# An adaLN feed-forward kernel: factor 1-d*d moved into the exponent of exp(k), two results moved from VectorE to ScalarE and GpSimd, and a new order of h tiles

**Trace summary.** How to read it: one execution, slowest core, us unless ns; L and a number is a source line. 1 busy time by engine, 2 the same in 40 slices (tenths; PEclk the granted TensorE clock), 3 DMA queues, 4 the chain that set the end, 5 groups by cost and what they waited for, 6 DMA issues and landing times.

```text
span 68.0 us, 890 instructions
## 1 busy us (share of the span) xinstructions
PE 45.4 (67%) x284; PEld 39.6 (58%) x284; DVE 57.2 (84%) x90; ACT 51.1 (75%) x85; POOL 16.6 (24%) x21
## 2 busy tenths in 40 slices
PE   0030000009999196999999599999999699998600
PEld 0020000006788195887799488789998499987300
DVE  0029999999898999999999999999999795899900
ACT  3448579999998999976999999499799961944000
POOL 3002000000000004999000699910004200490000
PEclk9999999999999999999999999999999999999999
DMA  0698998999998000000000040000400000000062
GB/s 0 201 179 221 386 406 346 411 298 359 356 366 330 4 10 0 0 0 0 0 5 0 5 164 0 0 0 0 154 0 0 0 0 10 0 0 0 10 228 90
DMA packets 2887, 7.71 MB, mean 113 GB/s; under 512 B 448, under 2 KB 704, under 8 KB 2880
## 3 DMA queue, kind: packets, MB, share of 16 engines
q1 hardware_dynamic: 2592, 7.34, 31.2%
q10 hardware_dynamic: 288, 0.27, 1.2%
HBM read 4.34 MB, written 1.05 MB: 79 GB/s over the span
## 4 chain that ended last, share of the span: by engine, by line
DVE 62%; issue 10%; PE 8%; ACT 7%; DMA 5%; POOL 2%; DVEq 1%
DVE ek L374 13%; DVE fwd L368 12%; DVE hdn L427 9%; DMA chan<-chan_in 5%; PE gu L552 5%; DVE y_hi L409 4%; DVE res L450 4%; PE gu L535 3%; DVE bonus L392 3%; DVE prod L412 3%; DVE h_lo L436 2%; DVE den L389 2%; DVE rest L415 2%; DVE bonus L399 2%; ACT fwd L258 2%
## 5 line engine op out<-in xcount | busy, mean ns | idle before, releaser
L569 PE MATMUL dn<-hdn,wd 128*128 128x256 f32 (+1 forms) x64 | 14.9, 386 | 1.5 <-DVE hdn L427 1.5
L569 PEld LDWEIGHTS dn<-hdn,wd 128*128 128x128 f32 (+1 forms) x64 | 11.7, 189 | 4.0 <-DVE hdn L427 1.0
L552 PE MATMUL gu<-y_hi,wgu_hi 128*128 128x256 f32 x84 | 11.7, 295 | 0.5 <-DVE y_hi L409 0.5
L278 ACT ACTIVATE sg<-gu,gu_scale 128x256 f32<-128x256 f32 (+1 forms) x24 | 9.9, 471 | 2.7 <-PE gu L552 2.7
L552 PEld LDWEIGHTS gu<-y_hi,wgu_hi 128*128 128x128 f32 x84 | 10.8, 197 | 1.8 <-DVE y_hi L409 0.9
L427 DVE SCALAR_TENSOR_TENSOR hdn<-gu,gu_scale,sg 128x256 f32<-128x256 f32 (+1 forms) x24 | 10.5, 475 | 1.1 <-ACT sg L278 1.0
L552 PE MATMUL gu<-y_lo,wgu_hi 128*128 128x256 f32 x88 | 11.1, 282 | 0.0
L535 PE MATMUL gu<-y_hi,wgu 128*128 128x256 f32 x8 | 4.1, 671 | 10.3 <-DVE y_hi L409 10.3
L552 PEld LDWEIGHTS gu<-y_lo,wgu_hi 128*128 128x128 f32 x88 | 10.7, 188 | 0.0
L374 DVE TENSOR_TENSOR_SCAN ek<-dk,fwd 128x1028 f32<-128x1028 f32 (+1 forms) x5 | 9.3, 1865 | 0.3 <-ACT fwd L258 0.3
L368 DVE TENSOR_TENSOR_SCAN fwd<-dk,ek 128x1028 f32<-128x1028 f32 (+1 forms) x5 | 9.4, 1872 | 0.2
(11 more groups left out here) (61 smaller groups left out, 68.9 us busy)
## 6 DMA issues: line engine op xcount, KB each, us to landing
wgu<-wgu_in SPq DMA_DIRECT2D x2, 704.0 KB, 8.7
wgu_hi<-wgu SPq DMA_DIRECT2D x2, 704.0 KB, 4.8
k<-k_in SPq DMA_DIRECT2D x4, 256.0 KB, 5.3
x<-x_in SPq DMA_DIRECT2D x4, 256.0 KB, 6.5
wd<-wd_in SPq DMA_DIRECT2D x1, 768.0 KB, 6.2
wd_hi<-wd SPq DMA_DIRECT2D x1, 768.0 KB, 4.0
out<-res SPq DMA_DIRECT2D x2, 256.0 KB, 2.4
out<-res ACTq DMA_DIRECT2D x1, 256.0 KB, 2.9
```

The source lines that it names most:

```text
L278: nc.scalar.activation(sg[0:rows, j], gu[j][0:rows, 0], ACT.Silu, scale=gu_scale[0:rows, b, j:j + 1]).then_inc(sg_s, 1)
L552: last = nc.tensor.matmul(gu[j][:, s], w_gu[:, c, 2 * j + s], as_read(part[:, b % 2, c]), start=first and s == 0 and c == 0, stop=final an ...
L569: last = nc.tensor.matmul(dn[:, c], wd[0:rows, j, c * P:(c + 1) * P], hdn[0:rows, b % 2, j], start=j == 0 and c == 0, stop=j == NF and c = ...
```

**Old kernel.**

- median of 3 runs: 70.26 us (70.02 to 70.46)
- the profiled execution: 69.83 us, its span 68.0 us
- VectorE (DVE) busy: 57.2 us, 84% of the span
- ScalarE (ACT) busy: 51.1 us, 75%
- TensorE (PE) busy: 45.4 us, 67%
- GpSimd (POOL) busy: 16.6 us, 24%
- chain that ended last: VectorE 62%, issue 10%, TensorE 8%, ScalarE 7%

**Task.**

```python
# r = x, k = v = fside, (4, 256, 256); w, u (256,); time_emb = cond (4, 64)
tf = sigmoid(sum(time_emb, -1))
decay = exp(-exp(w)) * (0.5 + 0.5 * tf)
ek = exp(minimum(k, 30.0)); ekv = ek * v
# scans over the 256 positions, forward and backward:
a = a * decay + ekv_t;  b = b * decay + ek_t
euk = exp(minimum(u + k, 30.0))
num = nf + nb - ekv + euk * v
den = df + db - ek + euk
y = sigmoid(r) * (num / maximum(den, 1e-8)) * (0.8 + 0.2 * tf)
g = (y @ gate_w.T) * gate_s;  u2 = (y @ up_w.T) * up_s     # 256 -> 704
out = x + ((silu(g) * u2) @ down_w.T) * down_s              # 704 -> 256
```

**Change tried.** The factor 1-d*d is no longer multiplied onto the forward sums of batches 1 to 3. ScalarE takes ln(1-d*d) once, and it enters exp(k) as a bias, by halves of 256 columns, since it differs by channel group. As the last step of a row must then be scaled otherwise, GpSimd writes the last decay of each row (`row_ends`) as d/sqrt(1-d*d). The backward scan waits for the forward scan alone. The results of batches 0 and 1 are made by ScalarE (dn times down_s into `down_scaled`) and GpSimd (plus x) in place of VectorE. The clamp of k of batch 3 goes to GpSimd. The six h tiles of batch 0 stand ahead of the numerator, the gating and the next forward scan of batch 1. Tanh is taken behind the silus, and the last stores are spread otherwise over the two queues. The diff leaves out declarations of tiles and semaphores.

```diff
@@ -63,12 +65,19 @@
 
         ones = sb("ones", [P, P])
         guard = sb("guard", [P, 1])
+        gain_guard = sb("gain_guard", [P, 1])
 
         tf = sb("tf", [P, 2, B])
         ew = sb("ew", [P, HC])
         dw = sb("dw", [P, HC])
         decay4 = sb("decay4", [P, HC, B])
         gain = sb("gain", [P, 2, HC, B])
+
+
+
+        log_gain = sb("log_gain", [P, HC, B])
+        root = sb("root", [P, HC, B])
+        edge4 = sb("edge4", [P, HC, B])
         gu_scale = sb("gu_scale", [P, B, 2 * NJ])
         wsum = sb("wsum", [P, 1 + HC])
         wjunk = sb("wjunk", [P, 1 + HC, max(NJ * H, (2 * NF + 1) * P)], BF16)
@@ -170,11 +184,12 @@
             sp.wait_ge(wd_s, 16)
             sp.dma_start(wd_hi[:, :, :].bitcast(F32), wd[:, :, :]).then_inc(wd_hi_s, 16)
             for b in range(B - 2):
-                sp.wait_ge(res_s, HC * (b + 1))
+                sp.wait_ge(res_p, b + 1)
                 sp.dma_start(out[:, b], res[:, b % 2]).then_inc(out_s[b % 2], 16)
-            for c in range(HC):
-                sp.wait_ge(res_s, HC * (B - 1) + c + 1)
-                sp.dma_start(out[:, B - 1, c], res[:, (B - 1) % 2, c]).then_inc(out_last_s, 16)
+            sp.wait_ge(res_s, HC)
+            sp.dma_start(out[:, B - 2], res[:, B % 2]).then_inc(out_s[B % 2], 16)
+            sp.wait_ge(res_s, HC + 1)
+            sp.dma_start(out[:, B - 1, 0], res[:, (B - 1) % 2, 0]).then_inc(out_last_s, 16)
             sp.wait_ge(out_s[0], 16 * (B // 2))
             sp.wait_ge(out_s[1], 16 * (B // 2 - 1))
             sp.wait_ge(out_last_s, 16 * HC)
@@ -185,16 +200,27 @@
             nc.gpsimd.memset(dk[:, :, 0::SEG], 0.0).then_inc(zeros_s, 1)
             nc.gpsimd.memset(ek[:, :, :, :, T:SEG], 0.0).then_inc(zeros_s, 1)
             nc.gpsimd.memset(guard[:, :], LN_GUARD).then_inc(guard_s, 1)
+            nc.gpsimd.memset(gain_guard[:, :], GAIN_GUARD).then_inc(guard_s, 1)
 
             def weigh_values(b):
-                pool.wait_ge(ek_s, HC + b)
+                pool.wait_ge(ek_s, HC * (b + 1))
                 nc.gpsimd.tensor_tensor(ek[:, b, :, 1, 0:T], ek[:, b, :, 0, 0:T], k[:, b],
                                         ALU.mult).then_inc(ekv_s, 1)
+
+            def row_ends(b):
+                nc.gpsimd.tensor_scalar(
+                    dk[:, b, 1:2 * ROW + 1].rearrange("p (c s t) -> p c s t", c=HC, s=2)[:, :, :, T - 1],
+                    edge4[:, :, b:b + 1].broadcast_to([P, HC, 2]), 0.25, 1.0, ALU.mult, ALU.mult).then_inc(ends_s, 1)
 
             def gated(b):
                 pool.wait_ge(num_s, b + 1)
                 pool.wait_ge(gate_s, b - 1)
                 nc.gpsimd.tensor_tensor(bonus[:, b % 2], bonus[:, b % 2], th[:, b], ALU.mult).then_inc(gated_s, 1)
+
+            def result(b):
+                pool.wait_ge(x_in_s[b], 16)
+                pool.wait_ge(dscaled_s, HC * (b + 1))
+                nc.gpsimd.tensor_tensor(res[:, b % 2], down_scaled[:, :, :], x[:, b], ALU.add).then_inc(res_p, 1)
 
             def bonuses(b):
                 pool.wait_ge(euk_s, HC * (b + 1))
@@ -205,14 +231,20 @@
 
             pool.wait_ge(scal_v, 1)
             nc.gpsimd.tensor_scalar(gain[:, 0], decay4[:, :, :], -0.0625, -0.25, ALU.mult, ALU.add).then_inc(gain_s, 1)
+            pool.wait_ge(root_s, 1)
+            nc.gpsimd.tensor_tensor(edge4[:, :, :], root[:, :, :], decay4[:, :, :], ALU.mult).then_inc(edge_s, 1)
+            pool.wait_ge(edge_s, 1)
+            for b in range(1, B):
+                row_ends(b)
+            pool.wait_ge(k_in_s[B - 1], 16)
+            nc.gpsimd.tensor_scalar(kc[:, B - 1], k[:, B - 1], 30.0, 30.0, ALU.min, ALU.min).then_inc(kc_last_s, 1)
             for b in range(2, B):
                 pool.wait_ge(sg_s, NJ * (b - 2) + 1)
-                if b == 2:
-                    pool.wait_ge(gated_s, b)
-                else:
-                    gated(b - 1)
+                if b == 3:
+                    gated(2)
                 weigh_values(b)
                 bonuses(b)
+                result(b - 2)
             gated(B - 1)
             for j in range(ON_POOL):
                 pool.wait_ge(hdn_s, NJ * (B - 1) + j + 1)
@@ -229,8 +261,13 @@
                 nc.scalar.activation(ek[:, 0, c, 0, 0:T], kc[:, 0, c], ACT.Exp).then_inc(ek_s, 1)
 
             def exp_k(b):
-                act.wait_ge(kc_s, HC + b)
-                nc.scalar.activation(ek[:, b, :, 0, 0:T], kc[:, b], ACT.Exp).then_inc(ek_s, 1)
+                if b == B - 1:
+                    act.wait_ge(kc_last_s, 1)
+                else:
+                    act.wait_ge(kc_s, HC + b)
+                for c in range(HC):
+                    nc.scalar.activation(ek[:, b, c, 0, 0:T], kc[:, b, c], ACT.Exp,
+                                         bias=log_gain[:, c, b:b + 1]).then_inc(ek_s, 1)
 
             def exp_uk(b):
                 for c in range(HC):
@@ -240,14 +277,15 @@
             def tanhs(b):
                 act.wait_ge(x_in_s[b], 16)
                 nc.scalar.activation(th[:, b], x[:, b], ACT.Tanh, scale=0.5).then_inc(th_s, 1)
-                if b >= 2:
-                    act.wait_ge(th_s, b + 1)
-                    nc.scalar.activation(th[:, b], th[:, b], ACT.Identity, bias=ones[:, 0:1]).then_inc(gate_s, 1)
+
+            def gate(b):
+                act.wait_ge(th_s, b + 1)
+                nc.scalar.activation(th[:, b], th[:, b], ACT.Identity, bias=ones[:, 0:1]).then_inc(gate_s, 1)
 
             def decays(b):
                 nc.scalar.activation(
-                    dk[:, b, 1:2 * ROW + 1].rearrange("p (c s t) -> p c s t", c=HC, s=2)[:, :, :, 0:T],
-                    decay4[:, :, b:b + 1].unsqueeze(3).broadcast_to([P, HC, 2, T]), ACT.Copy,
+                    dk[:, b, 1:2 * ROW + 1].rearrange("p (c s t) -> p c s t", c=HC, s=2)[:, :, :, 0:T - 1],
+                    decay4[:, :, b:b + 1].unsqueeze(3).broadcast_to([P, HC, 2, T - 1]), ACT.Copy,
                     scale=0.25).then_inc(dk_s, 1)
 
             def scale_forward(b, c):
@@ -260,7 +298,7 @@
 
             def reciprocals(b):
                 if b == 0:
-                    act.wait_ge(guard_s, 1)
+                    act.wait_ge(guard_s, 2)
                 act.wait_ge(den_s, b + 1)
                 nc.scalar.activation(lnd[:, b % 2], den[:, b % 2], ACT.Ln, bias=guard[:, 0:1]).then_inc(ln_s, 1)
                 act.wait_ge(ln_s, b + 1)
@@ -282,6 +320,13 @@
                 rows = P if j < NF else TAIL
                 act.wait_ge(hdn_s, NJ * b + j + 1)
                 nc.scalar.activation(h_hi[0:rows, SPLIT.index(b), j], hdn[0:rows, b % 2, j], ACT.Copy).then_inc(hhi_a, 1)
+
+            def scale_down(b):
+                act.wait_ge(dn_s, b + 1)
+                if b >= 1:
+                    act.wait_ge(res_p, b)
+                for c in range(HC):
+                    nc.scalar.activation(down_scaled[:, c], dn[:, c], ACT.Copy, scale=col(C_DS + c)).then_inc(dscaled_s, 1)
 
             def weight_lows(weights, landed, n):
                 act.wait_ge(landed, 16)
@@ -309,6 +354,9 @@
             act.preload_act_table_set("natural_log_exp_and_others")
             weight_lows(wgu[:, 0], wgu_s[0], 0)
             reciprocals(0)
+            nc.scalar.activation(log_gain[:, :, :], gain[:, 1], ACT.Ln, bias=gain_guard[:, 0:1]).then_inc(lgain_s, 1)
+            act.wait_ge(lgain_s, 1)
+            nc.scalar.activation(root[:, :, :], log_gain[:, :, :], ACT.Exp, scale=-0.5).then_inc(root_s, 1)
             exp_k(1)
             weight_lows(wgu[:, 1], wgu_s[1], 1)
             decays(1)
@@ -316,23 +364,25 @@
             exp_k(2)
             exp_uk(2)
             decays(2)
-            scale_forward(1, 0)
-            scale_forward(1, 1)
             weight_lows(wd, wd_s, HC)
             act.preload_act_table_set("silu_and_others")
             for b in range(1, B):
-                tanhs(b)
                 for j in range(NJ):
                     silu(b - 1, j)
+                if b == 1:
+                    tanhs(1)
+                if b + 1 < B:
+                    tanhs(b + 1)
                 act.preload_act_table_set("natural_log_exp_and_others")
                 reciprocals(b)
                 if b + 1 < B:
-                    scale_forward(b + 1, 0)
-                    scale_forward(b + 1, 1)
+                    gate(b + 1)
                 if b == 1:
                     exp_k(3)
                     exp_uk(3)
                     decays(3)
+                if b < B - 1:
+                    scale_down(b - 1)
                 act.preload_act_table_set("silu_and_others")
             for j in range(WHOLE, NJ):
                 h_lead(B - 2, j)
@@ -340,8 +390,8 @@
                 silu(B - 1, j)
             for j in range(ON_POOL, NJ):
                 h_lead(B - 1, j)
-            act.wait_ge(res_s, HC * (B - 1))
-            act.dma_start(out[:, B - 2], res[:, B % 2]).then_inc(out_s[B % 2], 16)
+            act.wait_ge(res_s, 2 * HC)
```

(60 more changed lines are left out.)

**Effect.** The edit cost 0.62% of the run time.

| | before | changed |
|---|---|---|
| median of 13 runs | 70.33 us (69.95 to 70.55) | 70.66 us (70.25 to 70.91) |
| ratio to before | | 1.0062, 95% interval 1.0041 to 1.0084 |
| profiled execution, span | 69.83 us, 68.0 us | 70.63 us, 68.8 us |
| VectorE busy | 57.2 us in 90 instructions | 57.4 us in 85 instructions |
| GpSimd busy | 16.6 us | 26.1 us |

The kernel became slower by 0.33 us (medians), or 0.6%. Medians are compared and not the profiled executions: in the profile of the changed kernel y_hi of batch 3 comes 0.30 us later, and a further 0.5 us passes between the last result and the end of the span, a part that is 3.6 to 4.2 us long in the profiles of this case.

What follows compares the result with a forecast made beforehand. VectorE, busy 84% of the span, was taken to set the pace, joined by TensorE ahead of the last batch. Work leaving VectorE gave a 1.4 us shift: 70.26 - 1.4 = 68.86 us; predicted 68.85 us, range 68.1 to 69.9.

Steps and rivals of the forecast that it cites:

- the work that goes to GpSimd: Clamp, row ends and two additions on GpSimd: 0.1 us of stall allowed, GpSimd's 2.4 us path and VectorE's work being about equally long.
- the new order of batch 1: Batch 0's h tiles ahead of batch 1's numerator: mostly reorders VectorE, as the forward scan still waits for both; no gain counted.
- the 1.4 us of the sum: Shift by batch 3's forward scan, from work leaving VectorE; y_hi of batch 3 comes 1.4 us earlier, what follows is unchanged.
- The moved clamp and the dropped wait for ScalarE: Batch 3's clamp and a 0.30 us wait leave VectorE, bringing batch 1's backward scan forward by about 0.65 us.
- Moving the two results: Batch 0's two results, 0.8 us net, leave VectorE between batch 2's sums and batch 1's h tiles; batch 1's leave too.
- The chain into batch 3: Batch 2's silus, begun at 48.03 us after 0.55 us waiting for TensorE, release batch 3's table load, logarithm, reciprocal and y_hi.
- GpSimd's path from the numerator of batch 2 to the weighted values: GpSimd needs 2.4 us to batch 3's weighted values, about as long as VectorE's h tiles and wait; 0.1 us stall allowed.
- ScalarE's added work: Halved exponentials and two small activations on ScalarE: about 1 us added against 1.35 us of scaling removed.
- The prediction's list for ScalarE: Listed as added: halved exponentials and two small activations, about 1 us; as removed: 1.35 us of scaling.
- The counter-case named in the prediction: GpSimd's late additions delay batch 3's gating and weighted values 2 us or more, slowing VectorE: about 71.0 us; slower, chance 0.10.
- the regrouped stores: At the kernel's end the last store moves to another queue, worth 0.1 us at most.

**Why the prediction was wrong.**

The prediction was 68.85 us with a range of 68.1 to 69.9; the kernel took 70.66 us, 0.33 us more than before.

**The step that failed.** For the work that goes to GpSimd the prediction allowed 0.1 us, and that only as a wait of VectorE for GpSimd's results. That GpSimd's instructions lengthen VectorE's own stood at nothing in its sum. It also put the new order of batch 1 at nothing and did not mention that GpSimd's wait for VectorE's gating (numerator times 1 + tanh) goes with it. The measured main cause is that the two engines get in each other's way: an addition or product on GpSimd with two inputs in SBUF and an instruction on VectorE with two inputs in SBUF run one after the other. In the changed kernel VectorE's gating of batch 1 took 1.77 us in place of 0.69, because GpSimd's product exp(u+k) times k of batch 2 (the bonus) had begun 0.04 us earlier, and the backward scans of batches 2 and 3 took 2.94 and 2.66 us in place of 2.29. With a 4-column scaling stretched too (0.51 us against 0.15), about 2.5 us came back onto VectorE, where about 2.3 us had been taken off.

**How much each part cost.** Two collisions account for the miss.
- GpSimd's wait for the gating of batch 1, which the change dropped, while it also put the h tiles ahead of the gating. With the wait alone put back the kernel took 69.99 us, 0.7 us less by medians and 0.8 us by the ratios to the kernel before. With the old order of batch 1 put back as well it took 69.85 us, and the two ratios (0.9948 and 0.9955, each known to 0.003) cannot be told apart. So the missing wait cost this, and the new order brought nothing that these runs show.
- GpSimd's addition of x to batch 0's result. With the old order and the wait, and the additions of batches 0 and 1 cut to 8 columns, the kernel took 68.80 us, about 1.0 us less again (x is then left out of most of the output of these two batches). With the additions at full size the denominator sum of batch 2 had taken 1.60 us in place of 0.69. The addition of batch 1 cost VectorE nothing that shows: the scan of batch 3 took 2.67 us with it in full and cut down, and what held that scan was a bonus product.

Together the two cost 1.9 us by medians (70.66 less 68.80) and 1.7 us by ratios, where 0.1 us had been allowed. Once GpSimd kept out of the way, the removals were worth nearly the 1.4 us of the sum: 1.39 us by medians (70.19 us for the kernel before in the same comparison, less 68.80), 1.27 us by the ratio (1.05 to 1.50), and 1.03 us at y_hi of batch 3 in the two profiled executions (52.41 against 53.44 us). That this kernel's time falls on the predicted one is in part luck, since one term of the sum was too large. The moved clamp and the dropped wait for ScalarE were to bring batch 1's backward scan forward by 0.65 us; it began 3.37 us behind batch 1's forward scan in place of 3.71, which is 0.34 us, because the clamp on GpSimd lengthened the 4-column scaling by 0.36 us. The moved clamp thus gained next to nothing.

Moving the two results was no gain in the changed kernel either: made on VectorE again, with the rest as changed, the kernel took 70.64 us against 70.66.

**Why the kernel before did not suffer.** Its GpSimd gating and weighting of batches 2 and 3 ran beside the six h tiles, at 37.98 to 40.40 us, and the h tiles took 2.56 us, the same as always. An h tile reads one operand from PSUM, so it has one large operand in SBUF only. The kernel before also held GpSimd back until the gating of batch 1 was done: the gating ended at 26.33 us and GpSimd began at 26.48 us.

The Trainium skill, page "SBUF — State Buffer", section "SBUF: two separate sides", says that VectorE instructions with two SBUF inputs and GpSimd instructions that read SBUF take turns on a shared port pair, that the one which starts first keeps it for the whole instruction, and that the other blocks. The traces agree for GpSimd's two-input instructions: the gating that began 0.04 us behind a 1.27 us product took 1.08 us longer, and an 8-column addition that came during a scan took 2.09 us. They agree for GpSimd's one-input instructions where the scan begins first (the cap below). They do not agree where GpSimd's one-input instruction begins first: VectorE's numerator sum at 27.12 us took its usual 0.69 us while GpSimd's cap (25.80 to 27.72 us) was running, and a scan at 21.59 us took 2.28 us beside GpSimd's clamp, which ended at 22.24 us. There the measurement decides.

**The clock was not the cause.** TensorE was idle for 1.46 us behind the early down product, its granted clock fell to 0.50, that is 1.2 GHz of the two levels, and the next pass took 4.39 us in place of 2.88. But with ten filler matmuls in the gap the clock stayed at 1.00, the pass took 2.84 us, and the kernel still took 70.59 us: TensorE then waited 1.46 us for VectorE's h tiles. The executions of the changed kernel say the same: three of the 13 had a mean granted clock of 0.998 or more and took 70.26 to 70.88 us, and the seven at 0.960 to 0.970 took 70.25 to 70.88 us. The prediction had not foreseen the idle gap at all, and the fall of the clock behind it cost nothing that these times show.

**What held.** The chain into batch 3 was read rightly: the silus of batch 2 were still released by TensorE and their end still led to y_hi of batch 3, which was 0.30 us late in the changed kernel, near the 0.33 us of the medians. GpSimd's path from the numerator of batch 2 to the weighted values held the forward scan up by 0.1 us, as allowed. ScalarE's added work fitted: without the scaling of the forward sums, and with tanh behind them, its silus of batch 0 began at 23.96 us in place of 25.26. (The prediction's list for ScalarE left out the scaling of the two down products, 0.81 and 0.84 us, and counted one of three scalings that went; ScalarE's busy time fell from 51.1 to 50.2 us.) The counter-case named in the prediction, GpSimd slowing VectorE, had the right partners but put the delay in late weighted values and at 71.0 us. It deserved more than its chance of 0.10: the trace of before already had a product of VectorE at 0.86 us beside GpSimd's bonus product, against 0.69 us without it.

**What stays open.** The moved clamp and the regrouped stores were not timed alone. The new order of h tiles was not timed without any collision: with the wait put back the bonus product still lengthened the scan of batch 2, to 2.67 us.

**What to carry to other kernels.**

Before work is moved from a saturated VectorE to GpSimd, write beside each new GpSimd instruction which VectorE instructions will run at that time and how many of their operands come from SBUF. Beside the h tiles, which read PSUM, GpSimd's work cost nothing here; beside scans and two-input sums the saved time was paid back, 0.9 us for an addition that VectorE could do in 0.8. A wait that seems needless, such as GpSimd's for the gating, may be what keeps two engines apart: look for what it separates before it is dropped.

**What the runs showed of the hardware.**

- The waiting goes both ways. GpSimd's cap of exp(u+k) of batch 3, 1.92 us by itself, took 3.96 us when a forward scan began 0.04 us ahead of it, and its 8-column addition took 2.09 us during another scan; a long GpSimd record can be a wait.
- A delayed instruction shows no idle time ahead of it: the 1.08 us are inside the record of the gating, and VectorE counts as busy. An equal busy time with five instructions fewer was the sign.
- In the changed kernel the granted clock fell to 0.50 behind an idle time of TensorE of 1.46 us at 31.15 us. It did not fall behind one of 1.49 us at 21.97 us in the kernel before, nor behind the 1.46 us ahead of batch 1's down product in the kernel with the filler matmuls. The Trainium skill, page "TensorE: Matmul & The Clock Gate", section "What's actually happening", says that the throttled state is the default and that activity releases it; the full clock through the filled gap agrees with that.
